# Weighted values of 16-head attention in whole float32 on TensorE's two column halves, in place of two float32r parts

## The chip, the cores and the metric

The kernel runs on the 8 NeuronCores of one Trainium2 chip, one sample of the batch on each core, with no traffic between the cores. The time is in microseconds of device time, that of the slowest core. The engines of a core have their own instruction queues: TensorE (PE, and PEld for its weight loads), VectorE (DVE), ScalarE (ACT), GpSimd (POOL) and SyncE (SP), which issues most DMAs. They meet through semaphores.

## What is computed

One Flamingo block: gated cross-attention to a context of 1601 rows, then a gated mixture of experts. What bears on the change, from the reference:

```python
q = jnp.einsum('bsd,dhf->bshf', inputs_q, Wq) + bq      # 256 queries, 16 heads of 64
k = jnp.einsum('bsd,dhf->bshf', inputs_kv, Wk) + bk     # 1601 keys
v = jnp.einsum('bsd,dhf->bshf', inputs_kv, Wv) + bv
q = q / jnp.sqrt(jnp.asarray(DH, q.dtype))
scores = jnp.einsum('bqhf,bkhf->bhqk', q, k)
probs = jax.nn.softmax(scores, axis=-1)
x = jnp.einsum('bhqk,bkhf->bqhf', probs, v)             # the weighted values
out = jnp.einsum('bqhf,hfd->bqd', x, Wo) + bo
```

All arrays are float32. After the attention come a layer norm, a router over 7 experts with the top 2, and 8 gated expert layers (one shared) of width 352.

## The kernel before

**Number formats.** TensorE takes float32r operands (a rounded float32) or float32. A product that is to be exact enough in float32r is written as three matmuls over operands split into two parts, `hi` (the rounded value) and `lo` (the rest); `split3` (L1039) does this for scores, queries and values. Transposes (against the identity `ident`) and the projection by `wo2` take plain float32.

**One head.** Loop `for n in range(H)` runs on every engine, in an order written out by hand. Per head TensorE makes 24 matmuls for the scores (2 query tiles of 128 by 4 key chunks by 3 passes), 26 transposes of the exponentials (13 key tiles by 2 query tiles) into the two banks of `T`, up to 12 matmuls for new values in bank `QO`, 3 for the next head's query, the weighted values of head n-1 into bank `PV`, and the projection of head n-2 from `o_sb`. The key tiles are 12 of 128 rows and one of 65.

**Probabilities.** ScalarE turns scores into `probs` (L538) and TensorE transposes them in groups of up to four tiles. For each group ScalarE copies the bank into the `hi` part of `probsT` (`probs_hi`, L524, and L521 for the 65-row tile), then VectorE subtracts that from the bank into the `lo` part (`probs_lo`, L750, L745), which frees the bank (`t_free`). There are 7 groups in a head.

**Values.** `values` computes the values of four heads (a quarter `q`) two key tiles at a time. ScalarE copies the bank to `vstage` (L500), GpSimd splits it into `vs` with two operations (L425, L427). The first four groups are split by ScalarE and VectorE straight from the bank (`first_values_hi`, L510, `first_values_lo`, L714). GpSimd also splits the experts' weights, in order with these.

**Weighted values.** `weighted_values(n, g)` (L1184) handles key tiles 0 to 3, 4 to 7, 8 to 11 and 12 for g = 0 to 3. For a key tile the stationary operand is `vs[..., kt, a, :, :]`, whose 128 columns are the head's 64 `hi` and 64 `lo` columns, and the 256 queries of `probsT` stream past twice, once for the `hi` and once for the `lo` part. So a head has 26 matmuls, and `PV` holds hi sums in its upper 64 partitions and lo sums in its lower 64. `wo2` holds Wo twice, on both partition halves, so the projection adds the two.

In the head loop, `weighted_values(n-1, 0)` stands between the transposes of group 5 and the projection; groups 1, 2 and 3 stand together at the end, with the query projection of the next head pair (`queries_pair`) between 2 and 3 in every second head.

Of the kernel before, what the change touches and what calls it, by code (L numbers as in the profile page):

```python
# [31 lines left out]
P = 128  # L32
# [51 lines left out]
def bank_order():  # L84
# [30 lines left out]
    for key in qo:  # L115
        if key[0] in ("qp", "qA") or key == ("V", 0, 1):
# [4 lines left out]
    return t_at, qo_at, split_at, staged_at  # L121


T_AT, QO_AT, QO_SPLIT_AT, STAGED_AT = bank_order()
# [14 lines left out]
def build(nc, x, ctx, g_xattn, g_ffn, Wq, bq, Wk, bk, Wv, bv, Wo, bo,  # L139
# [33 lines left out]
    vstage = sb("vstage", [P, 2, BANK])  # L173
# [58 lines left out]
    ev_full, ev_hi, ev_free = sem("ev_full"), sem("ev_hi"), sem("ev_free")  # L232
    v_staged, v_step, v_split = sem("v_staged"), sem("v_step"), sem("v_split")
    d_full, d_hi, d_lo = sem("d_full"), sem("d_hi"), sem("d_lo")
# [95 lines left out]
    def _(pool):  # L330
# [53 lines left out]
        pool.wait_ge(t_hi, T_AT["bias"] + 1)  # L384
# [31 lines left out]
        def split_values(q, g):  # L416
            i = STAGED_AT[("V", q, g)]
            t0, m = V_GROUPS[g]
            n = KLAST if t0 == KT - 1 else P
            part = lambda s: vs[0:n, q % 2, t0:t0 + m, :, s, :].rearrange("p t a f -> p (t a) f")  # L420
            raw = vstage[0:n, i % 2, 0:m * QH * DH].rearrange("p (t f) -> p t f", f=DH)
            pool.wait_ge(v_staged, i + 1)
            if q >= 2 and g == 0:
                pool.wait_ge(pv_done, QH * (q - 1))
            pool.tensor_tensor(part(0), raw, ones[0:n, 0:1].unsqueeze(2).to_broadcast([n, m * QH, DH]), ALU.mult).then_inc(v_step, 1)  # L425
            pool.wait_ge(v_step, i + 1)
            pool.tensor_tensor(part(1), raw, part(0).bitcast(F32), ALU.subtract).then_inc(v_split, 1)  # L427

        for q in range(H // QH):
            for g in range(0 if q else 4, len(V_GROUPS)):  # L430
                split_values(q, g)
            if q == 1:
                pool.wait_ge(wr_loaded, 32)
                pool.wait_ge(zeros, 2 + NR + 2)

                steps[0] += 1
# [4 lines left out]
            if q == 2:  # L441
                split_expert(1)
# [957 lines left out]
```

## Time and profile before

| | us |
|---|---|
| median of 3 runs | 268.83 (268.80 to 269.09) |
| the profiled execution | 268.7 |
| its span on the slowest core (core 5) | 266.9 |
| spans of the 8 cores | 262.7 to 266.9 |
| TensorE busy | 254.0 (95%) |
| VectorE busy | 207.6 (78%) |
| ScalarE busy | 175.0 (66%) |
| GpSimd busy | 108.2 (41%) |

The profiled execution took 1.8 us more than its span, which lies outside the first and the last instruction. Busy times of TensorE are modelled: a matmul's duration reaches past the point at which the next one starts, so rates are read from the starts of consecutive entries, not from durations.

### The profile page before, as it was taken

Reading aid. Unit: us, or ns where it says so; the run is one execution under the profiler, and the core shown is the slowest. Engines: PE = TensorE matmul, PEld = TensorE weight load, DVE = VectorE, ACT = ScalarE, POOL = GpSimd, SP = SyncE. Lnnn points to the kernel's source line nnn. Section 1 sums busy time; section 2 is a strip of 40 time slices with the busy share of each in tenths; the row PEclk is TensorE's granted clock in tenths of the full one; section 3 lists DMA queues with packets and bytes.
Section 4 is the critical chain, followed back from the end, with each engine's and each line's share of the span. In section 5 each row is a group of like instructions: output and inputs, shape, how many; then the busy total and the mean of one; then the engine's idle time right before and its main releaser. Section 6 shows DMA issues by size and latency. Waiting matters only on the chain.

```text
span 266.9 us, 5248 instructions; the slowest of 8 cores (262.7 to 266.9 us)
## 1 busy us (share of the span) xinstructions
PE 254.0 (95%) x1835; PEld 233.6 (88%) x1835; DVE 207.6 (78%) x520; ACT 175.0 (66%) x368; POOL 108.2 (41%) x118
## 2 busy tenths in 40 slices
PE   5799999999999999999999999999998999889995
PEld 4588789999999999999999999999986888889994
DVE  2357998878887988787879887878779799539975
ACT  2225776777677667776777777777775767446763
POOL 4179871333333545151518060615194427440000
PEclk9959999999999999999999999999999999999999
DMA  4696000000140020000000200000004020200000
GB/s 92 186 240 100 2 2 4 0 0 2 25 139 0 4 81 0 2 1 2 0 2 0 82 2 0 2 0 4 0 19 145 2 81 2 81 2 0 4 1 20
DMA packets 11657, 8.91 MB, mean 33 GB/s; under 512 B 1566, under 2 KB 11120, under 8 KB 11632
## 3 DMA queue, kind: packets, MB, share of 16 engines
q1 hardware_dynamic: 11312, 8.44, 12.3%
q8 instruction: 15, 0.25, 0.3%
q10 hardware_dynamic: 320, 0.14, 0.2%
q14 instruction: 10, 0.08, 0.1%
HBM read 8.45 MB, written 0.13 MB: 32 GB/s over the span
## 4 chain that ended last, share of the span: by engine, by line
PE 81%; DVE 7%; DMA 4%; ACT 3%; issue 1%; POOL 1%; SPq 1%; DVEq 0%; POOLq 0%
PE S L1039 25%; PE PV L1184 16%; PE T L1161 16%; PE QO L1039 9%; PE S L1320 4%; DMA ctx_raw<-in_ctx 4%; PE QO L1194 2%; DVE cmax L754 2%; PE T L1320 2%; PE PV L1352 2%; ACT probs L538 1%; DVE probsT L750 1%; PE QO L1352 1%; POOL w_over L413 1%; DVE dsum L772 1%
## 5 line engine op out<-in xcount | busy, mean ns | idle before, releaser
L1039 PE MATMUL S<-ctxT,qT 128*128 128x512 f32 (+2 forms) x384 | 90.5, 365 | 0.6 <-ACT probs L538 0.6
L524 ACT ACTIVATE probsT<-T 128x512 fp32r<-128x512 f32 x94 | 56.4, 601 | 44.2 <-PE T L1161 44.1
L754 DVE TENSOR_REDUCE cmax<-S 128x1 f32<-128x512 f32 (+2 forms) x128 | 70.2, 568 | 17.3 <-PE S L1039 15.7
L1039 PEld LDWEIGHTS S<-ctxT,qT 128*128 128x128 f32 x384 | 63.1, 194 | 7.2 <-ACT probs L538 0.8
L1161 PE MATMUL T<-ident,probs 128*128 128x128 f32 (+1 forms) x406 | 63.2, 275 | 2.2 <-DVE probsT L750 1.9
L425 POOL TENSOR_TENSOR vs<-vstage,ones 128x512 fp32r<-128x512 f32 (+1 forms) x24 | 23.2, 968 | 97.0 <-ACT vstage L500 97.0
L750 DVE TENSOR_TENSOR probsT<-T,probsT 128x512 fp32r<-128x512 f32 x94 | 62.3, 679 | 0.0
L538 ACT ACTIVATE probs<-S,shift 128x802 f32<-128x802 f32 x64 | 59.0, 929 | 0.5 <-DVE shift L768 0.2
L1184 PE MATMUL PV<-probsT,vs 128*128 128x256 f32 (+1 forms) x416 | 57.0, 284 | 0.1
L1161 PEld LDWEIGHTS T<-ident,probs 128*128 128x128 f32 (+1 forms) x406 | 48.5, 140 | 9.6 <-DVE probsT L750 2.6
L1184 PEld LDWEIGHTS PV<-probsT,vs 128*128 128x128 f32 (+1 forms) x416 | 51.4, 188 | 0.6 <-issue 0.3
L427 POOL TENSOR_TENSOR vs<-vstage,vs 128x512 fp32r<-128x512 f32 (+1 forms) x24 | 28.6, 1191 | 1.9
L1039 PE MATMUL QO<-wv_s,ctxT 128*128 128x256 f32 (+1 forms) x138 | 22.2, 294 | 0.0
L1039 PEld LDWEIGHTS QO<-wv_s,ctxT 128*128 128x128 f32 (+1 forms) x138 | 17.6, 184 | 0.0
L500 ACT ACTIVATE vstage<-QO 128x512 f32<-128x512 f32 (+1 forms) x24 | 13.5, 563 | 4.0 <-PE QO L1039 2.9
L789 DVE SCALAR_TENSOR_TENSOR x<-QO,rden,x 128x128 f32<-128x128 f32 x32 | 9.7, 345 | 5.5 <-PE QO L1194 5.4
L538 ACT ACTIVATION_READ_ACCUMULATOR probs<-S,shift 128x1 f32 x64 | 13.1, 205 | 0.0
L413 POOL TENSOR_TENSOR w_over<-w_raw,w_over 128x960 fp32r<-128x960 f32 x5 | 11.2, 2245 | 3.5 <-ACT w_over L609 2.5
L1194 PE MATMUL QO<-wo,o_sb 128*128 128x128 f32 x64 | 10.1, 281 | 0.7 <-ACT o_sb L543 0.7
L410 POOL TENSOR_TENSOR w_over<-w_raw,ones 128x960 fp32r<-128x960 f32 x3 | 5.4, 1785 | 12.8 <-PE QO L1039 6.9
L694 DVE SCALAR_TENSOR_TENSOR qp<-QO,bcol,qp 128x256 fp32r<-128x256 f32 x8 | 3.9, 483 | 7.7 <-ACT qp L483 7.7
L1205 PE MATMUL S<-ident 128*128 128x128 f32 x45 | 8.1, 343 | 1.7 <-POOL ident L335 1.7
(182 smaller groups left out, 308.9 us busy)
## 6 DMA issues: line engine op xcount, KB each, us to landing
w_raw<-in_L_ffn_routed_gate SPq DMA_DIRECT2D x7, 176.0 KB, 2.3
w_raw<-in_L_ffn_routed_up SPq DMA_DIRECT2D x7, 176.0 KB, 2.4
wo<-in_L_xattn_Wo SPq DMA_DIRECT2D x2, 512.0 KB, 11.9
w_raw<-in_L_ffn_routed_down SPq DMA_DIRECT2D x14, 64.0 KB, 2.2
ctx_raw<-in_ctx SPq DMA_DIRECT2D x3, 256.0 KB, 8.7
wq_raw<-in_L_xattn_Wq SPq DMA_DIRECT2D x1, 448.0 KB, 10.0
probs<-in_L_xattn_bk SPq DMA_DIRECT2D x1, 448.0 KB, 10.8
wk_raw<-in_L_xattn_Wk SPq DMA_DIRECT2D x1, 448.0 KB, 8.3
```

Of the source, the lines that this page charges most:

```text
L413: pool.tensor_tensor(w[:, 1, full], w_raw[:, k, full], w[:, 0, full].bitcast(F32), ALU.subtract)
L425: pool.tensor_tensor(part(0), raw, ones[0:n, 0:1].unsqueeze(2).to_broadcast([n, m * QH, DH]), ALU.mult).then_inc(v_step, 1)
L427: pool.tensor_tensor(part(1), raw, part(0).bitcast(F32), ALU.subtract).then_inc(v_split, 1)
L524: act.activation(probsT[:, n % 2, 0, kt:kt + 4, qt * P:(qt + 1) * P], bank.rearrange("p (m q) -> p m q", m=4), ACT.Copy).then_inc(signal, 1)
L538: act.activation(probs[:, u % 3, at:at + w], S[:, 2 * part:2 * part + 2, :].rearrange("p c n -> p (c n)")[:, 0:w], ACT.Exp, bias=shift[:, ...
L750: dve.tensor_tensor(part(1), bank.rearrange("p (m q) -> p m q", m=4), part(0).bitcast(F32), ALU.subtract).then_inc(signal, 1)
L754: dve.tensor_reduce(cmax[:, qt, c:c + 1], S[:, c, 0:CHUNKS[c][2]], AX.X, ALU.max).then_inc(chunk_max, 1)
L1039: last = pe.matmul(o, stationary(s), moving(m), start=start and i == 0, stop=stop and i == 2)
L1161: last = pe.transpose(bank[0:w, i * P:(i + 1) * P], probs[:, (2 * n + qt) % 3, kt * P:kt * P + w], ident[:, :])
L1184: last = pe.matmul(PV[:, 0:SQ], vs[0:w, q % 2, kt, a, :, :].rearrange("p s f -> p (s f)"), probsT[0:w, n % 2, s, kt, :], start=(kt == 0 an ...
L1194: last = pe.matmul(QO[:, t * D:(t + 1) * D], o_sb[:, n % 2, t * P:(t + 1) * P], wo2[:, n, :], start=True, stop=True)
L1320: last = pe.matmul(o[0:n, :], expert(e)[:, s, part * HID + at:part * HID + at + n], xnT[:, m, :], start=(i == 0), stop=(i == 2))
```

## The change

`vs` and `probsT` are no longer split. Both hold whole float32 values, at half the size. ScalarE copies the values from the bank straight into `vs`, for all groups; `vstage` and GpSimd's splits of it are gone, so GpSimd's splits of expert weights stand directly behind its work for the output bias. The probabilities are copied once, by VectorE, with no ScalarE step. The semaphores `v_staged`, `v_step` and `v_split` become `v_copied`, and `T_SPLIT_AT` counts the groups of `T` that are still split.

A head has 13 matmuls for the weighted values in place of 26, in float32, each with 64 stationary columns. Even key tiles write partitions 0 to 63 of `PV`, odd ones 64 to 127, and the projection by `wo2` adds the halves as before.

```diff
-    vs = sb("vs", [P, 2, KT, QH, 2, DH], F32R, attn_only)
+    vs = sb("vs", [P, 2, KT, QH, DH], F32, attn_only)
-    probsT = sb("probsT", [P, 2, 2, KT, SQ], F32R, attn_only)
+    probsT = sb("probsT", [P, 2, KT, SQ], F32, attn_only)
...
+            if q >= 2 and g == 0:
+                act.wait_ge(pv_done, QH * (q - 1))
+            act.activation(vs[0:n, q % 2, t0:t0 + m, :, :].rearrange("p t a f -> p (t a f)"), bank[0:n, 0:m * QH * DH],
+                           ACT.Copy).then_inc(signal, 1)
...
-        def probs_lo(n, g):
-            bank, signal = (drain_bank(g), d_lo) if drains(n, g) else (bank_of(("P", n, g)), t_free)
...
+        def copy_probs(n, g):
+            if drains(n, g):
+                bank, signal = drain_bank(g), d_copied
+                dve.wait_ge(d_full, list(DRAIN).index(g) + 1)
+            else:
+                bank, signal = T[:, T_AT[("P", n, g)] % 2, :], t_free
+                dve.wait_ge(t_full, T_AT[("P", n, g)] + 1)
+            if g == 0 and n >= 2:
+                dve.wait_ge(pv_done, n - 1)
...
+                dve.tensor_copy(probsT[:, n % 2, kt:kt + 4, qt * P:(qt + 1) * P],
+                                bank.rearrange("p (m q) -> p m q", m=4)).then_inc(signal, 1)
...
             for kt in range(t0, t0 + m):
                 w = KLAST if kt == KT - 1 else P
-                for s in range(2):
-                    last = pe.matmul(PV[:, 0:SQ], vs[0:w, q % 2, kt, a, :, :].rearrange("p s f -> p (s f)"),
-                                     probsT[0:w, n % 2, s, kt, :], start=(kt == 0 and s == 0), stop=(kt == KT - 1 and s == 1))
+                side = kt % 2
+                last = pe.matmul(PV[side * DH:(side + 1) * DH, 0:SQ], vs[0:w, q % 2, kt, a, :], probsT[0:w, n % 2, kt, :],
+                                 start=(kt < 2), stop=(kt >= KT - 2))
             if g == 3:
                 last.then_inc(pv_done, 1)
```

TensorE's instructions of head 4 from the last transposes of its first query tile to the next head's first scores, before. Here `T<-ident,probs` are transposes, `QO<-qp,wkT` the next query, `QO<-xnT,wq_s` the pair's query projection and `PV<-probsT,vs` the weighted values:

```order
L1161 MATMUL T<-ident,probs 128x128 x4
L1039 MATMUL QO<-qp,wkT 128x256 x3
L1161 MATMUL T<-ident,probs 128x128 x4
L1184 MATMUL PV<-probsT,vs 128x256 x16
L1039 MATMUL QO<-xnT,wq_s 128x256 x3
L1184 MATMUL PV<-probsT,vs 128x256 x2
L1039 MATMUL S<-ctxT,qT 128x512 x3
```

The same place of the changed kernel:

```order
L1093 MATMUL T<-ident,probs 128x128 x4
L971 MATMUL QO<-qp,wkT 128x256 x3
L1093 MATMUL T<-ident,probs 128x128 x4
L1115 MATMUL PV<-probsT,vs 64x256 x8
L971 MATMUL QO<-xnT,wq_s 128x256 x3
L1115 MATMUL PV<-probsT,vs 64x256
L971 MATMUL S<-ctxT,qT 128x512 x3
```

Nothing moved; 18 matmuls onto 128 partitions are 9 onto 64 each. In all there are 39 such unbroken groups in the changed program: 15 of 4 tiles, 7 of 9, 8 of 8, 8 of 1 and one of 13.

ScalarE's instructions from one second-tile exponential to the next head's, in a middle head before:

```order
L524 ACTIVATE probsT<-T 128x4x128 x2
L543 ACTIVATE o_sb<-PV 128x256
L524 ACTIVATE probsT<-T 128x4x128
L500 ACTIVATE vstage<-QO 128x512
L538 ACTIVATE probs,den<-S,shift 128x802
L538 ACTIVATE probs,den<-S,shift 128x799
L524 ACTIVATE probsT<-T 128x4x128
L521 ACTIVATE probsT<-T 65x256
L500 ACTIVATE vstage<-QO 128x512
L524 ACTIVATE probsT<-T 128x4x128
L491 ACTIVATE qT<-QO 128x256
L524 ACTIVATE probsT<-T 128x4x128
```

The same place of the changed kernel:

```order
L502 ACTIVATE o_sb<-PV 128x256
L483 ACTIVATE vs<-QO 128x512
L497 ACTIVATE probs,den<-S,shift 128x802
L497 ACTIVATE probs,den<-S,shift 128x799
L483 ACTIVATE vs<-QO 128x512
L471 ACTIVATE qT<-QO 128x256
```

The seven copies of probabilities are gone from ScalarE, and the copy of the values goes to `vs`. On VectorE the seven subtractions `probsT<-T,probsT` of a head stand as seven copies `probsT<-T` in the same places.

## Rows read from the trace of the kernel before

**Rows 1.** Cores and dies: span, mean granted TensorE clock

```profile
core 5: 266.9 us, clock 0.987
...
die 0 (median of its cores): 264.3 us, clock 0.994
die 1 (median of its cores): 265.0 us, clock 0.987
```

**Rows 2.** Page, part 1: busy time, share of the span, instructions

```profile
PE 254.0 (95%) x1835; PEld 233.6 (88%) x1835; DVE 207.6 (78%) x520; ACT 175.0 (66%) x368; POOL 108.2 (41%) x118
```

**Rows 3.** Waits of TensorE: waiter, releaser, us in total, times, longest

```profile
PE T L1161 <- DVE probsT L750: 1.9, 2, 1.3
...
PE QO L1194 <- ACT o_sb L543: 0.7, 1, 0.7
PE S L1039 <- ACT probs L538: 0.6, 1, 0.6
```

**Rows 4.** One steady head: stretch, length, busy PE, PEld, DVE, ACT, POOL, clock, DMA

```profile
114.90:127.88 12.98, 12.98 (x98) 12.01 (x97) 10.24 (x27) 9.29 (x21) 4.64 (x4) 1.00 0.01 2
```

**Rows 5.** Timeline of TensorE in that head: start us, us, what, xcount

```profile
114.20 1.10 PE L1184 MATMUL PV<-probsT,vs 128*128 128x256 f32 x8
115.14 0.65 PE L1194 MATMUL QO<-wo,o_sb 128*128 128x128 f32 x4
115.62 0.60 PE L1161 MATMUL T<-ident,probs 128*128 128x128 f32 x4
115.98 1.36 PE L1039 MATMUL S<-ctxT,qT 128*128 128x512 f32 x6
117.17 0.38 PE L1161 MATMUL T<-ident,probs 128*65 128x128 f32 x2
117.31 0.95 PE L1039 MATMUL QO<-wv_s,ctxT 128*128 128x256 f32 x6
118.10 1.28 PE L1039 MATMUL S<-ctxT,qT 128*128 128x512 f32 x6
119.21 0.60 PE L1161 MATMUL T<-ident,probs 128*128 128x128 f32 x4
119.74 0.61 PE L1039 MATMUL QO<-qp,wkT 64*128 64x256 f32 x3
120.29 0.66 PE L1161 MATMUL T<-ident,probs 128*128 128x128 f32 x4
120.70 2.36 PE L1184 MATMUL PV<-probsT,vs 128*128 128x256 f32 x18
122.89 0.39 PE L1039 MATMUL S<-ctxT,qT 128*128 128x512 f32 x1
```

**Rows 6.** Timeline of TensorE, an even head, the broken group

```profile
133.64 2.12 PE L1184 MATMUL PV<-probsT,vs 128*128 128x256 f32 x16
135.59 0.52 PE L1039 MATMUL QO<-xnT,wq_s 128*128 128x256 f32 x3
135.95 0.40 PE L1184 MATMUL PV<-probsT,vs 65*128 65x256 f32 x2
136.19 0.63 PE L1039 MATMUL S<-ctxT,qT 128*128 128x512 f32 x2
```

**Rows 7.** Timeline of TensorE at the last head

```profile
226.63 0.61 PE L1194 MATMUL QO<-wo,o_sb 128*128 128x128 f32 x4
226.99 3.29 PE L1184 MATMUL PV<-probsT,vs 128*128 128x256 f32 x26
230.96 0.68 PE L1194 MATMUL QO<-wo,o_sb 128*128 128x128 f32 x4 [0.67 <-ACT o_sb L543]
```

**Rows 8.** Page, part 5, the groups that the change touches: busy, mean ns, idle before

```profile
L524 ACT ACTIVATE probsT<-T 128x512 fp32r<-128x512 f32 x94 | 56.4, 601 | 44.2 <-PE T L1161 44.1
...
L425 POOL TENSOR_TENSOR vs<-vstage,ones 128x512 fp32r<-128x512 f32 (+1 forms) x24 | 23.2, 968 | 97.0 <-ACT vstage L500 97.0
L750 DVE TENSOR_TENSOR probsT<-T,probsT 128x512 fp32r<-128x512 f32 x94 | 62.3, 679 | 0.0
```

More of the change, by code:

```diff
@@ L115, in bank_order @@
     for key in qo:
-        if key[0] in ("qp", "qA") or key == ("V", 0, 1):
+        if key[0] in ("qp", "qA"):
             split_at[key] = count
@@ L120, in bank_order @@
             staged_at[key] = len(staged_at)
-    return t_at, qo_at, split_at, staged_at
-T_AT, QO_AT, QO_SPLIT_AT, STAGED_AT = bank_order()
+    t_split_at = {key: i for i, key in enumerate(key for key in t if key[0] != "P")}
+    return t_at, t_split_at, qo_at, split_at, staged_at
+T_AT, T_SPLIT_AT, QO_AT, QO_SPLIT_AT, STAGED_AT = bank_order()
 def freed(key):
@@ L414, in split_expert @@
             pool.tensor_tensor(w[0:n, 1, tail], w_raw[0:n, k, tail], w[0:n, 0, tail].bitcast(F32), ALU.subtract).then_inc(we_lo, 1)
[L416 to L436, printed above, removed]
-                pool.tensor_tensor(wr_bias[:, :], wr_raw[:, :], rb[:, :], ALU.mult).then_inc(pool_step, 1)
-                pool.wait_ge(pool_step, steps[0])
-                two_parts(wr[:, 0, :], wr[:, 1, :], wr_bias[:, :], ones[:, 0:NE], wr_split)
-                split_expert(0)
-            if q == 2:
-                split_expert(1)
+        pool.wait_ge(wr_loaded, 32)
+        pool.wait_ge(zeros, 2 + NR + 2)
+        steps[0] += 1
+        pool.tensor_tensor(wr_bias[:, :], wr_raw[:, :], rb[:, :], ALU.mult).then_inc(pool_step, 1)
+        pool.wait_ge(pool_step, steps[0])
+        two_parts(wr[:, 0, :], wr[:, 1, :], wr_bias[:, :], ones[:, 0:NE], wr_split)
+        split_expert(0)
+        split_expert(1)
         split_expert(2)
@@ L609, in expert_hi @@
             act.activation(w[0:n, 0, tail], w_raw[0:n, k, tail], ACT.Copy).then_inc(act_hi, 1)
-        for g in (4, *DRAIN):
-            probs_hi(H - 1, g)
         act.wait_ge(scores, 8 * H)
@@ L675, in bank_of @@
         def bank_of(key):
-            dve.wait_ge(t_hi, T_AT[key] + 1)
+            dve.wait_ge(t_hi, T_SPLIT_AT[key] + 1)
             return T[:, T_AT[key] % 2, :]
@@ L837, in _ @@
             exp_shift(n, 0)
-            if n == 0:
-                first_values_lo(0)
-                first_values_lo(1)
-            else:
-                probs_lo(n - 1, 4)
+            if n >= 1:
+                copy_probs(n - 1, 4)
                 den_reciprocal(n - 1)
-                probs_lo(n - 1, 5)
+                copy_probs(n - 1, 5)
             if n == 1:
@@ L877, in _ @@
         den_sum(n)
-        probs_lo(n, 3)
+        copy_probs(n, 3)
         den_reciprocal(n)
-        probs_lo(n, 4)
+        copy_probs(n, 4)
         den_gate(n)
         for g in DRAIN:
-            probs_lo(n, g)
+            copy_probs(n, g)
         accumulate(n - 1)
@@ L1169, in weighted_values @@
             if drains(n, last):
-                pe.wait_ge(d_lo, list(DRAIN).index(last) + 1)
+                pe.wait_ge(d_copied, list(DRAIN).index(last) + 1)
             else:
@@ L1174, in weighted_values @@
             if v in STAGED_AT:
-                pe.wait_ge(v_split, STAGED_AT[v] + 1)
-            else:
+                pe.wait_ge(v_copied, STAGED_AT[v] + 1)
+            if q == 0:
                 pe.wait_ge(ev_free, len(PV_VALUES))
-                pe.wait_ge(qo_free, freed(("V", 0, 1)))
             if g == 0 and n:
```

93 lines of the change are left out of this document (19 added, 74 removed).

## The prediction

> **What bounds the kernel now.** I read the cores first. The slowest is core 5 with a span of 266.9 us, and TensorE ran at full granted clock (2.4 GHz) nearly throughout: a mean of 0.987, and both dies within 0.3% of each other [rows 1]. No core is disturbed, so times can be read from core 5. The profiled execution took 268.7 us, 1.8 more than its span; the median is 268.83. I build the sum on 268.7 and add 0.1 at the end.
>
> TensorE is busy for 95% of the span, VectorE for 78%, ScalarE for 66% [rows 2]. A busy share is an average, so the waits come next: TensorE waits 1.9 us in all for VectorE's probability splits, in two places, 0.7 us for ScalarE's last copy of `PV`, and 0.6 us for an exponential [rows 3]. Nothing else in the 16 heads is worth naming. In a steady head of 12.98 us TensorE is busy for all 12.98, VectorE for 10.24, ScalarE for 9.29 and GpSimd for 4.64 [rows 4]. So the heads cost what TensorE's own instructions cost, one after another. Work taken from ScalarE, VectorE and GpSimd is worth only those few waits. Everything hangs on how long the new weighted values hold TensorE.
>
> **Prices on TensorE.** The ends of its matmuls are modelled, so I take the distance between starts. The 8 weighted-value matmuls at 114.20 are followed by the projection at 115.14: 0.94 us, 0.1175 each for 256 columns in float32r. The 18 at 120.70 take until 122.89: 2.19 us, which is 18 x 0.1175 plus 0.08, a small start-up that every stretch of matmuls behind transposes shows (6 matmuls from 117.31 to 118.10 take 0.79, again 0.08 more than 6 x 0.1175) [rows 5]. A head thus spends 0.94 + 2.19 = 3.13 us on weighted values, and one with the pair's queries in between the same (2.55 us less three matmuls, 0.36) [rows 6]. Sixteen heads: 50.1 us.
>
> For float32 there is the projection. Its 2 instructions per head are 4 entries in the trace, so a float32 matmul is run as two. The 4 take from 115.14 to 115.62, 0.48 us [rows 5]; at the last head they take 0.36, from 226.63 to 226.99 [rows 7], and what follows there is a stretch of float32r matmuls with its start-up of 0.08, so 0.44 in all. That is 0.11 us per entry for only 128 columns, against 0.1175 for 256 in float32r: a column costs a float32 entry about twice as much. I take T = 0.22 us for a float32 entry of 256 columns, with 0.21 (twice 256 columns at 2.4 GHz) and 0.24 (twice 0.12, from the 0.48) as bounds.
>
> **What the change removes.** 416 float32r matmuls, 50.1 us of TensorE. On ScalarE 112 copies of probabilities (94 recorded at 0.60 us [rows 8]); on GpSimd 48 splits of values; on VectorE nothing in number: seven subtractions of 0.68 us a head become seven copies. A copy of this shape on VectorE is not in the trace. ScalarE's takes 0.60 and the subtraction 0.68, so it costs between 0.60 and 0.70; VectorE has 2.7 us to spare in a head, and either value is hidden. ScalarE's copy of values goes to another tile at the same size, at no change. GpSimd's expert splits come earlier; they finish before anybody needs them now, and were 97 us idle in between [rows 8]. A bank of `T` comes free after one step in place of two, and the waits of 1.9 us [rows 3] shrink. One of them lies behind VectorE's own long operations, which stay, so I credit 0.7 us and keep 0 to 2.3 for the range.
>
> **What it adds, if the halves overlap.** 208 float32 matmuls, 416 entries of T. Entries of one half must follow one another; an entry of the other half can stream beside them. A key tile's first entry then starts beside the second entry of the tile before. In program order, k tiles take (k + 1) T: the first entry and the last have no partner. Four tiles take 5T = 1.10 us (before 0.94, +0.16). Nine tiles take 10T + 0.08 = 2.28 (before 2.19, +0.09). Where something stands between tiles 11 and 12, it is 9T + 2T + 0.08 = 2.50 (before 2.19, +0.31). The 39 unbroken groups are 15 of four, 7 of nine, 8 pairs of eight and one, and one of thirteen, which takes 14T = 3.08 against 26 x 0.1175 = 3.06. Sum: 15 x 0.16 + 7 x 0.09 + 8 x 0.31 + 0.02 = 5.5 us. In the whole of T this is 247 T; with T at 0.21 the term is 3.1, with 0.24 it is 10.5.
>
> **Going in and out.** The trace of before has no column halves, but it has a case in which TensorE uses half of its rows: the next head's query, 64 rows by 128 columns. From the four transposes at 119.21 over three such matmuls and four more transposes to 120.70 it takes 1.49 us [rows 5]. The same with full rows would be 0.36 (four transposes, 115.62 to 115.98) + 0.44 (six matmuls of 0.79 less three of 0.1175) + 0.36 = 1.16. The visit to a half-row shape costs 0.33 us. By contrast the step from float32r to the float32 projection shows at most 0.04 (0.48 against 4 x 0.11), and the transposes of only 65 columns show none. I take the half-row visit as the nearest case, since there too a smaller part of the array is addressed: 39 visits x 0.33 = 12.9 us. Bounds: 39 x 0.05 = 2, and 39 x 0.45 = 17.6.
>
> The Trainium skill says on its page "TensorEngine Tiling (Array Packing)", section "Key Properties", that a change of tiling mode drains TensorE while a change of tile within a mode does not. The query's 0.33 us [rows 5] agrees for rows; no row of before shows columns. By that rule the count is 39 visits, as in the sum; if a change of side were to drain as well, it would be 208 and the kernel far slower than any case below.
>
> **The sum.** 268.7 + 5.5 + 12.9 - 0.7 = 286.4, and 286.5 against the median. This is **slower by 17.7 us**, 6.6%. The tail keeps its shape: the last head's weighted values start at 226.99 when the projection before them is issued [rows 7], not when a copy lands, so the shorter chain of copies gains nothing there.
>
> **Rivals.** *The halves do not overlap* (the change does not do what it says). For it: nothing in the trace shows two matmuls of different tiles streaming together; every entry starts at the full distance. Against: nothing before had the chance, TensorE does keep instructions in progress side by side (its weight loads are busy for 233.6 us beside 254.0 of matmuls [rows 2]), and two float32 streams at 0.22 us each ask for no more columns per microsecond than one float32r stream at 0.1175 [rows 5]. These two reasons give overlap the larger chance. The term 247T becomes 416T: + 169 x 0.22 = 37 us, so 324 us, with bounds of 316 and 328 (T, and a cheaper way in and out).
>
> The Trainium skill, page "TensorE: Matmul & The Clock Gate", section "Part 3: Packing small matmuls — row/col tiling", gives a speedup of 2.38 for three column tiles, and so an efficiency of 0.79. No run so far shows it. As an estimate by that page two halves would bring 1.59, and 416T = 91.5 us would become 57.7 in place of 54.3: about 290 us.
>
> *Cheap way in.* The shape of the columns may change as quietly as number formats do: 39 x 0.08 = 3 us in place of 12.9, and so 277 us. For it: the 65-column transposes at 117.17 start and end at the normal distance [rows 5]. Against: 65 columns may not count as a half.
>
> *Faster.* If going in and out costs 0.03 us, if each half runs its own entries without regard to program order (4T, 10T, 8T and 2T for the groups: 224T = 49.3 us, and with 24 start-ups of 0.08 it is 51.2), and if all of TensorE's waits on the copies (1.9 + 0.6 us) go, the sum is 268.7 + 1.1 + 1 - 2.5 = 268.3, and with T at 0.21 it is 266. It turns on the price of a visit: even with T at 0.21, above 0.09 us a visit it is lost, and the nearest row shows 0.33 [rows 5].
>
> **Chances.** Overlap with dear visits 0.50 (281 to 292), overlap with cheap ones 0.15 (272 to 280), no overlap 0.25 (316 to 328), faster 0.08, no change 0.02. The prediction is that of the first, 286.5. To leave no more than 0.2 outside, the range must hold the first two and most of the third: 272 to 326. About 0.2% is what a measurement of this kernel can tell from no change; by that, faster 0.08, same 0.02, slower 0.90.
>
> **What would show it.** In the changed profile: two entries per float32 matmul, 416 in all; starts of consecutive entries in a group of nine about 0.11 us apart on average if the halves overlap (18 entries in 2.2), 0.22 if not. The distance from the transposes ahead of a group to its first entry, and from its last to what follows, adds up to the visit, 0.33 more than before. A steady head of 13.9 us without the pair's queries and 14.4 with them; with no overlap 16.3 or more. ScalarE near 115 us busy. The prediction is wrong if the steady head is under 13.3 us or over 15, if TensorE waits for VectorE's copies in every head, or if the granted clock falls.

## The result and the profile after

| | before | after |
|---|---|---|
| median, us | 268.96 (4 runs, 268.80 to 269.55) | 279.03 (4 runs, 277.96 to 279.70) |
| span of the slowest core | 266.9 (core 5) | 277.8 (core 3) |
| mean of the 8 spans | 264.7 | 273.5 |

The changed kernel is slower by 10.1 us: the ratio is 1.037, with a 95% interval of 1.032 to 1.041. The prediction was 286.5 us, in a range of 272 to 326.

The spans and granted clocks of the cores, after (the counterpart of [rows 1]):

```profile
core 3: 277.8 us, clock 0.982
core 4: 276.7 us, clock 0.979
die 0 (median of its cores): 273.1 us, clock 0.993
die 1 (median of its cores): 272.6 us, clock 0.999
```

No die is disturbed here, and the medians below leave out the few runs in which one took longer at a lower granted clock. The slowest core is one whose first data came late (its first wait, below), so the steady heads are the place to look.

Busy time of each engine from the page of after, and the groups that the change touched (line, engine, operation, operands, count; busy us, mean ns; idle before and its releaser):

```profile
PE 265.0 (95%) x1835; PEld 214.0 (77%) x1835; DVE 206.7 (74%) x516; ACT 117.0 (42%) x256; POOL 56.5 (20%) x70
...
L1093 PE MATMUL T<-ident,probs 128*128 128x128 f32 (+1 forms) x406 | 63.0, 275 | 1.4 <-DVE probsT L688 1.4
L688 DVE COPY probsT<-T 128x512 f32<-128x512 f32 x94 | 62.3, 679 | 0.0
L1115 PE MATMUL PV<-probsT,vs 128*64 128x256 f32 (+1 forms) x416 | 57.1, 388 | 0.7 <-DVE probsT L688 0.7
...
L483 ACT ACTIVATE vs<-QO 128x512 f32<-128x512 f32 (+1 forms) x25 | 14.1, 564 | 64.6 <-PE QO L971 64.6
```

ScalarE has gone from 175.0 to 117.0 us and GpSimd from 108.2 to 56.5 against [rows 2], and nothing of that shows in the time, because TensorE is still busy for 95% of a longer span. VectorE's plain copy takes 0.68 us, just as much as the subtraction that it replaced. The 416 entries of the weighted values are there.

The waits of TensorE, after, to be held against [rows 3] (us in total, times, longest):

```profile
PE T L1002 <- DMA ctx_raw<-in_ctx: 3.9, 1, 3.9
...
PE T L1093 <- DVE probsT L688: 1.4, 2, 1.0
PE PV L1115 <- DVE probsT L688: 0.7, 1, 0.7
PE QO L1125 <- ACT o_sb L502: 0.7, 1, 0.7
```

One head after, from projection to projection without and with the pair's queries (us, then busy us of each engine and the granted clock); [rows 4] is the same view of before:

```profile
175.87:189.36 13.49, 13.49 (x98) 10.77 (x96) 10.18 (x26) 5.62 (x13) 0.00 (x0) 1.00 0.01 2
162.00:175.87 13.87, 13.87 (x97) 10.71 (x95) 10.54 (x26) 5.54 (x14) 0.00 (x0) 1.00 0.00 1
```

TensorE fills the head to the last tenth of a microsecond, as before, at the full clock. The second window begins 0.43 us inside its head, so that head is 14.30 us (it is of kind A in the table below, one quarter further on).

The steady part of the program repeats every four heads (the values of four heads are made together). The distances from projection to projection in its second such quarter, read from the slowest core's trace, serve for all runs below. Kinds A and C are the heads with the pair's queries and have three groups of weighted values, B and D have two:

| us | A | B | C | D | sum |
|---|---|---|---|---|---|
| before | 13.28 | 12.97 | 13.00 | 12.15 | 51.40 |
| after | 14.23 | 13.52 | 13.85 | 12.83 | 54.43 |

TensorE's timeline of such a stretch, after (start, us, what, count), answers to [rows 5] and, in its first rows, to [rows 6]:

```profile
166.79 0.66 PE L1093 MATMUL T<-ident,probs 128*128 128x128 f32 x4
167.38 1.95 PE L1115 MATMUL PV<-probsT,vs 128*64 128x256 f32 x16
169.25 0.61 PE L971 MATMUL QO<-xnT,wq_s 128*128 128x256 f32 x3
169.79 0.65 PE L1115 MATMUL PV<-probsT,vs 65*64 65x256 f32 x2
170.37 0.98 PE L971 MATMUL S<-ctxT,qT 128*128 128x512 f32 x3
...
174.86 1.08 PE L1115 MATMUL PV<-probsT,vs 128*64 128x256 f32 x8
175.87 0.71 PE L1125 MATMUL QO<-wo,o_sb 128*128 128x128 f32 x4
176.42 0.60 PE L1093 MATMUL T<-ident,probs 128*128 128x128 f32 x4
...
181.63 2.38 PE L1115 MATMUL PV<-probsT,vs 128*64 128x256 f32 x18
183.93 0.96 PE L971 MATMUL S<-ctxT,qT 128*128 128x512 f32 x3
```

Eight entries (4 tiles) hold TensorE for 1.01 us (0.94 before), 18 for 2.30 (2.19), 16 for 1.87 (1.95), and the two of the lone 65-row tile for 0.58 (0.24). So inside the groups of four tiles and more little was lost. The rest is lost at their edges: four transposes ahead of a group now take 0.59 us to its first entry in place of 0.41, and the projection behind one takes 0.55 in place of 0.48.

Matched entry by entry from start to start, on the slowest core of each, the weighted values take 3.6 us more, the entry ahead of each group 4.7 more and the one behind it 3.5 more, each summed over the 39 groups: 11.8 us. A wait of 0.73 for VectorE inside the last group comes on top. Everything else together is 1.7 us shorter, which gives the 10.9 us between the two spans.

### The profile page after: what moved, and what is told of

It is laid out like the page before. It is cut to its first block, busy times and chain, and to the rows that moved or that the text cites. A ratio compares the mean times of both kernels' runs of the same rounds, so it can differ in the third digit from the quotient of the medians.

```text
span 277.8 us, 5061 instructions; the slowest of 8 cores (270.6 to 277.8 us)
## 1 busy us (share of the span) xinstructions
PE 265.0 (95%) x1835; PEld 214.0 (77%) x1835; DVE 206.7 (74%) x516; ACT 117.0 (42%) x256; POOL 56.5 (20%) x70
## 4 chain that ended last, share of the span: by engine, by line
PE 85%; DVE 4%; DMA 3%; issue 2%; ACT 1%; POOL 1%; SPq 1%; DVEq 0%; POOLq 0%
PE S L971 26%; PE PV L1115 17%; PE T L1093 16%; PE QO L971 10%; PE S L1251 4%; DMA ctx_raw<-in_ctx 3%; PE QO L1125 3%; PE T L1251 2%; DVE cmax L693 2%; PE PV L1283 2%; PE QO L1283 1%; PE PV L971 1%; DVE probsT L688 1%; POOL w_over L412 1%; DVE rden L719 1%
## 5 line engine op out<-in xcount | busy, mean ns | idle before, releaser
L971 PE MATMUL S<-ctxT,qT 128*128 128x512 f32 (+2 forms) x384 | 91.9, 369 | 0.0
L688 DVE COPY probsT<-T 128x512 f32<-128x512 f32 x94 | 62.3, 679 | 0.0
L1115 PE MATMUL PV<-probsT,vs 128*64 128x256 f32 (+1 forms) x416 | 57.1, 388 | 0.7 <-DVE probsT L688 0.7
L1115 PEld LDWEIGHTS PV<-probsT,vs 128*64 128x64 f32 (+1 forms) x416 | 28.4, 136 | 17.6 <-issue 3.6
L483 ACT ACTIVATE vs<-QO 128x512 f32<-128x512 f32 (+1 forms) x25 | 14.1, 564 | 64.6 <-PE QO L971 64.6
L471 ACT ACTIVATE qT<-QO 128x256 fp32r<-128x256 f32 x15 | 5.8, 385 | 29.2 <-PE QO L971 29.2
L1125 PEld LDWEIGHTS QO<-wo,o_sb 128*128 128x128 f32 x64 | 8.3, 190 | 6.5 <-issue 6.5
L1125 PE MATMUL QO<-wo,o_sb 128*128 128x128 f32 x64 | 11.3, 298 | 0.7 <-ACT o_sb L502 0.7
L409 POOL TENSOR_TENSOR w_first<-w_raw,ones 128x960 fp32r<-128x960 f32 x1 | 1.8, 1787 | 43.6 <-DMA w_raw<-in_L_ffn_shared_down 43.6
L502 ACT ACTIVATE o_sb<-PV 128x256 f32<-128x256 f32 x16 | 6.2, 385 | 8.5 <-PE PV L1115 8.5
## 6 DMA issues: line engine op xcount, KB each, us to landing
wo<-in_L_xattn_Wo SPq DMA_DIRECT2D x2, 512.0 KB, 10.9
```

The source lines that it names most:

```text
L483: act.activation(vs[0:n, q % 2, t0:t0 + m, :, :].rearrange("p t a f -> p (t a f)"), bank[0:n, 0:m * QH * DH], ACT.Copy).then_inc(signal, 1)
L688: dve.tensor_copy(probsT[:, n % 2, kt:kt + 4, qt * P:(qt + 1) * P], bank.rearrange("p (m q) -> p m q", m=4)).then_inc(signal, 1)
L971: last = pe.matmul(o, stationary(s), moving(m), start=start and i == 0, stop=stop and i == 2)
L1115: last = pe.matmul(PV[side * DH:(side + 1) * DH, 0:SQ], vs[0:w, q % 2, kt, a, :], probsT[0:w, n % 2, kt, :], start=(kt < 2), stop=(kt >= K ...
L1125: last = pe.matmul(QO[:, t * D:(t + 1) * D], o_sb[:, n % 2, t * P:(t + 1) * P], wo2[:, n, :], start=True, stop=True)
```

## The experiments

**Is there overlap?** `e1_one_half` sends all tiles to the same half. `e2_full_width` does that and gives the stationary operand 128 columns (the head's own and its neighbour's), so that the array is never divided. Only the head's own 64 partitions of the result are copied on.

```diff
 # e1, against the changed kernel
-                side = kt % 2
+                side = 0
...
-                                 start=(kt < 2), stop=(kt >= KT - 2))
+                                 start=(kt == 0), stop=(kt == KT - 1))
 # e2, against the changed kernel
+                pair = vs[0:w, q % 2, kt, a // 2 * 2:a // 2 * 2 + 2, :].rearrange("p a f -> p (a f)")
-                last = pe.matmul(PV[side * DH:(side + 1) * DH, 0:SQ], vs[0:w, q % 2, kt, a, :], probsT[0:w, n % 2, kt, :],
-                                 start=(kt < 2), stop=(kt >= KT - 2))
+                last = pe.matmul(PV[:, 0:SQ], pair, probsT[0:w, n % 2, kt, :], start=(kt == 0), stop=(kt == KT - 1))
```

> The changed kernel with every key tile on partitions 0 to 63 of PV; the other half of o_sb is zero and stays zero. Theory: the two halves stream together, which is why the changed kernel's entries come in pairs 7 ns apart. Then all 416 float32 entries follow one another at about 0.216 us, 89.9 us in place of 224 slots of 0.216 (48.4 us), the 39 ways in and out stay: 279 + 41 = 320 us. Rival: the pairs come from something else (two entries of one matmul, or a defect of the record): the same 279 us.

> As the kernel with one half, but the stationary operand is 128 columns wide (the values of a head and of its neighbour), so no half of the array is ever addressed and only this head's 64 partitions of PV are copied. Theory: a way in and out of the 64-column shape costs about 0.30 us, 39 times, 12 us; without it the kernel takes 320 - 12 = 308 us, and a float32 entry still 0.216. Rival: the price belongs to the number format, float32 behind float32r, and not to the shape: 320 us, like the one half.

Measured: 317.8 us and 306.3 us, one run each, both 2 us under what was expected; the quarter takes 64.81 us (16.78, 16.15, 16.42, 15.46) and 61.46 (15.82, 15.48, 15.45, 14.71). The group of nine tiles in `e1_one_half`, in a timeline of TensorE:

```profile
141.37 4.10 PE L1118 MATMUL PV<-probsT,vs 128*64 128x256 f32 x18
```

4.10 against the 2.38 above. The start of a group, cut so that the window ends 0.07 us (after, first row) or 0.13 us (`e1_one_half`, second row) behind the first entry:

```profile
181.63 0.44 PE L1115 MATMUL PV<-probsT,vs 128*64 128x256 f32 x2
```

```profile
141.37 0.43 PE L1118 MATMUL PV<-probsT,vs 128*64 128x256 f32 x1
```

With two halves two entries are under way inside the time of one; with one half there is one. The trace has the starts to the nanosecond. Within a group of nine of the changed kernel they are, in us from the first, next to those with one half:

```
two halves  0  .007  .267 .274  .483 .490  .699 .705 ... 1.562 1.569  1.778  1.998   next instruction at 2.305
one half    0  .267  .483  .698  .914  1.130 1.346 1.562 ...          3.504  3.724   next instruction at 4.032
```

A float32 entry of 256 columns takes 0.216 us of its half, and two halves run side by side at no loss. `e1_one_half` against `e2_full_width` also gives the price of a visit, that is, of one unbroken group of half-width entries: same order, same number of entries, but a stationary operand of 128 columns, so that the array is not divided. By the two times it is (317.8 - 306.3) / 39 = 0.29 us, by the quarters, which leave the start of the program out, (64.81 - 61.46) / 10 = 0.33 us. Entry by entry the two traces differ by 0.34 us at 36 of the 39 groups, whether of one tile or of nine, by 0.29 at two and by 0.14 at the last: 13.0 us in all. So the price goes with the group and not with its entries. It is not one of float32 behind float32r either, since `e2_full_width` has that too.

**Which rule sets the start of an entry?** Call the 0.216 us of an entry a slot. The prediction took program order as binding: a tile's first entry pairs with the second entry of the tile before, so k tiles take k + 1 slots. The starts above say otherwise (18 entries in 10 slots, of which the odd ninth tile has two alone), but in that order both rules agree to within a slot. `e3_two_by_two` takes the halves two tiles at a time. If an entry could not overtake, four entries of one half would stand ahead of four of the other, and almost nothing would overlap.

```diff
-                side = kt % 2
+                side = kt // 2 % 2
...
-                                 start=(kt < 2), stop=(kt >= KT - 2))
+                                 start=(kt in (0, 2)), stop=(kt >= KT - 2))
```

> The changed kernel with two key tiles in a row on each half (tiles 0, 1 on the first, 2, 3 on the second, and so on). Theory A: an entry starts as soon as its half is free, however many entries of the other half stand before it: the time stays at 279 us, and a group of four tiles keeps 4 slots. Theory B: TensorE looks only one matmul ahead, so the second tile of a half holds back the other half's first: a group of four takes 6 slots in place of 4, and a group of nine about 14 in place of 10, (15 x 2 + 15 x 4) x 0.216 = 19 us more, 298 us.

Measured: 280.3 us, one run. Its group of nine:

```profile
127.57 2.38 PE L1115 MATMUL PV<-probsT,vs 128*64 128x256 f32 x18
```

The same 2.38 us as with alternating tiles, and a quarter of 54.67 us against 54.43. The first two entries of a group, now of tiles 0 and 2, start 13 ns apart, though three more entries for the first half stand between them in the program. The order within a group does not matter up to this distance: entries are not held back by an earlier one for the other half. By slots of 0.216 us the program's groups take 4, 8, 10, 2 and 14 slots, 224 in all, where the prediction counted 247.

**Can the number of visits be cut?** `e4_merged` makes all 13 tiles of a head in one group at its end, 16 visits in place of 39. `e8_merged_late` adds to it that the projection moves behind the next transposes. `e5_pair_last` is the small version: only the pair's queries move, from between tiles 11 and 12 to behind tile 12, which leaves 31 visits.

```diff
 # e4
-                weighted_values(n - 1, 0)
...
-                weighted_values(n - 1, 1)
-                weighted_values(n - 1, 2)
             if n % 2 == 0 and n // 2 + 1 < NP:
                 queries_pair(n // 2 + 1)
...
-                weighted_values(n - 1, 3)
+                for g in range(4):
+                    weighted_values(n - 1, g)
 # e5
-                weighted_values(n - 1, 1)
-                weighted_values(n - 1, 2)
+                for g in range(1, 4):
+                    weighted_values(n - 1, g)
             if n % 2 == 0 and n // 2 + 1 < NP:
                 queries_pair(n // 2 + 1)
...
-                weighted_values(n - 1, 3)
```

> The changed kernel with all 13 tiles of a head in one unbroken group at the end of the head, behind the pair's query projection: 16 ways in and out in place of 39, the same 224 slots. Theory: 23 x 0.30 = 7 us less, 272 us, still above the kernel before. Rival 1: the price goes with the tiles and not with the visits: 279 us. Rival 2: PV is complete later against the copies and the transposes, and TensorE waits for VectorE's copies in each head, 0.3 us or more a head: 277 us or above.

> The kernel with one unbroken group of 13 tiles, which took 290.2 us, with the projection of head n-2 one place later, behind the four transposes that followed it. Theory: there TensorE waits 0.9 us in each head ahead of the projection because bank QO is still being copied by ScalarE, work that the weighted values of tiles 0 to 3 had covered before; the transposes (0.36 us) cover part of it: 15 x 0.36 = 5.4 us less, 285 us. Rival: the wait is for the copy of PV and moves with the projection or VectorE's chain to the next exponential gets longer: 290 us.

> The changed kernel with the pair's query projection (and the two single pieces of work of heads 1 and 3) behind the weighted values of key tile 12 in place of ahead of it, so that tiles 4 to 12 form one unbroken group in every head: 31 ways in and out in place of 39, and the bank QO is not asked for earlier than before. Theory: 8 x 0.30 = 2.4 us less, 276.6 us. Rival: ScalarE's exponential behind the pair's copy comes later by 0.6 us, and the next head's third score chunk waits for it: the gain is lost, 279 us or more.

`e4_merged` took 290.2 us (4 runs; ratio to before 1.079, 1.075 to 1.083), so it is slower by 11 us where 7 were to be won. TensorE's waits, and what stands in a steady head:

```profile
PE QO L1125 <- issue: 8.2, 12, 0.7
PE QO L971 <- DVE qT L650: 2.1, 6, 0.3
```

```profile
124.51 0.95 PE L971 MATMUL QO<-wv_s,ctxT 128*128 128x256 f32 x6
126.19 0.68 PE L1125 MATMUL QO<-wo,o_sb 128*128 128x128 f32 x4 [0.73 <-issue]
126.71 0.60 PE L1093 MATMUL T<-ident,probs 128*128 128x128 f32 x4
...
145.58 0.66 PE L1093 MATMUL T<-ident,probs 128*128 128x128 f32 x4
146.59 0.62 PE L971 MATMUL QO<-xnT,wq_s 128*128 128x256 f32 x3 [0.35 <-DVE qT L650]
147.13 3.24 PE L1115 MATMUL PV<-probsT,vs 128*64 128x256 f32 x26
```

ScalarE's side of it:

```profile
125.49 0.60 ACT L483 ACTIVATE vs<-QO 128x512 f32<-128x512 f32 x1 [4.05 <-PE QO L971]
```

The projection writes bank `QO`, which ScalarE must first empty of new values. The copy ends at 126.09 and the projection starts at 126.19. The page calls the wait "issue", since no semaphore event is tied to it, but the row of ScalarE shows what ended. In the changed kernel the weighted values of tiles 0 to 3 stood in that place for 1.01 us and covered the copy. They were taken from the place where they hid something. The pair's queries lost their cover in the same way and wait for `qT` (0.35). `e8_merged_late` moved the projection back behind four transposes. It took 292.1 us (one run). Its quarter is 57.63 us (15.15, 14.17, 15.11, 13.20), that of `e4_merged` 57.41 (15.14, 14.19, 14.62, 13.46): the head of kind D gained 0.26, that of kind C lost 0.49, and A and B did not change, although four transposes of 0.36 us now stood in the hole. The trace shows what took the place of the wait: those transposes now wait themselves, for the copy by which VectorE frees their bank of `T`.

```profile
PE T L1093 <- DVE probsT L688: 11.0, 15, 1.2
```

In the head of kind B they start at 126.03 us, 0.05 behind the end of that copy, and the projection at 126.52. My 285 fell, and the rival, 290, which named VectorE's chain as one of two causes, was nearer. The weighted values had covered two copies, one of ScalarE and one of VectorE.

`e5_pair_last` took 276.9 us (3 runs, 276.8 to 277.4; ratio to before 1.033, 1.025 to 1.040), near the 276.6 that was expected, but not for the whole reason. In the quarter, kinds A and C went from 14.23 and 13.85 to 14.08 and 13.69, 0.15 and 0.16 each, which is 1.2 us for eight visits. The rest of the 2.1 between the two medians is not the visits'; the ratios to before, 1.037 and 1.033, are 1.1 us apart, and their intervals overlap. The visit did give its price: from the first entry of tile 4 to the next transposes 3.46 us pass in place of 3.80. But the six score matmuls behind those transposes take 1.38 (to 115.90) in place of 1.20 (to 118.28). The changed kernel and `e5_pair_last`, then ScalarE in the latter:

```profile
117.08 1.35 PE L971 MATMUL S<-ctxT,qT 128*128 128x290 f32 x6
```

```profile
114.52 1.54 PE L971 MATMUL S<-ctxT,qT 128*128 128x290 f32 x6
```

```profile
114.03 0.92 ACT L497 ACTIVATE probs<-S,shift 128x799 f32<-128x799 f32 x1
```

The fourth of the six starts at 115.10, behind the exponential that ends at 114.95. That is the rival's wait, and it took half of the price back.

**What else moved: VectorE beside GpSimd.** The heads in which TensorE had waited for VectorE were not the same before and after. Before, in head 14, on all eight cores (VectorE's, GpSimd's and TensorE's timelines, one fence each):

```profile
201.01 2.08 DVE L772 TENSOR_TENSOR dsum<-den 128x2 f32<-128x2 f32 x1
203.01 0.45 DVE L754 TENSOR_REDUCE cmax<-S 128x1 f32<-128x290 f32 x1
```

```profile
200.81 2.25 POOL L413 TENSOR_TENSOR w_over<-w_raw,w_over 128x960 fp32r<-128x960 f32 x1
```

```profile
204.11 0.66 PE L1161 MATMUL T<-ident,probs 128*128 128x128 f32 x4 [1.31 <-DVE probsT L750]
```

A sum of two columns takes 0.15 us elsewhere (for instance at 225.74); here it takes 2.08, ends when GpSimd's subtraction ends, and delays the copies behind it. After, GpSimd's expert splits come earlier. The same happens, for 1.7 us, in head 5 of four of the eight cores (the expectations below call it head 4), and in the last head of all eight, for 1.5 us, to the small `rden` product. Core 3:

```profile
89.64 1.74 DVE L711 TENSOR_TENSOR dsum<-den 128x2 f32<-128x2 f32 x1
...
236.90 1.52 DVE L719 TENSOR_SCALAR rden<-drec,tg 128x2 f32<-128x2 f32 x1
238.33 1.27 DVE L688 COPY probsT<-S 128x512 f32<-128x512 f32 x2
```

```profile
89.11 2.25 POOL L412 TENSOR_TENSOR w_spare<-w_raw,w_spare 128x960 fp32r<-128x960 f32 x1
...
236.17 2.22 POOL L412 TENSOR_TENSOR w_over<-w_raw,w_over 128x960 fp32r<-128x960 f32 x1
```

```profile
92.41 0.66 PE L1093 MATMUL T<-ident,probs 128*128 128x128 f32 x4 [0.97 <-DVE probsT L688]
...
239.66 1.51 PE L1115 MATMUL PV<-probsT,vs 128*64 128x256 f32 x10 [0.73 <-DVE probsT L688]
```

The Trainium skill has this rule on its page "SBUF — State Buffer", section "SBUF: two separate sides": a VectorE operation with two inputs in SBUF and a GpSimd operation that reads SBUF exclude each other for the whole instruction. The trace agrees for `dsum` (0.15 to 2.08 us beside GpSimd's 2.25). Two experiments change nothing but the form of that sum, to a reduction over one operand:

```diff
-            dve.tensor_tensor(dsum[:, n % 2, :], den[:, n % 2, :, 0], den[:, n % 2, :, 1], ALU.add).then_inc(den_step, 1)
+            dve.tensor_reduce(dsum[:, n % 2, :], den[:, n % 2, :, :], AX.X, ALU.add).then_inc(den_step, 1)
```

> The changed kernel with the sum of the two denominators made by a reduction over one operand in place of an addition of two operands (VectorE, 2 results per partition). Theory: a VectorE instruction with two SBUF operands stands still while GpSimd works on an expert's weights; in head 4 of the changed kernel this makes the sum 1.7 us long on some cores and TensorE wait 1.1 us. With one operand the sum stays at 0.15 us and the slowest core gains 1.1 us: 278 us. The gating (rden) still stands still beside GpSimd in head 3 and in the last head. Rival: VectorE waits for something else there, the sum stays long: 279 us.

> The same edit of the sum in the kernel before. There the sum is 2.1 us long in head 14 on every core, beside GpSimd's 2.2 us long subtraction of expert weights, and TensorE waits 1.5 us. Theory: 0.15 us for the sum, and 1.5 us less: 267.5 us, faster than both kernels. Rival: the next VectorE instruction (the gating) stands still in its place, or the wait is not GpSimd's: 269 us.

In the changed kernel: 278.4 us (4 runs; ratio 1.038, 1.031 to 1.045). In the kernel before: 267.9 (12 runs) beside 268.9 (14 runs), a ratio of 0.998, 0.995 to 1.001. The long `dsum` is gone from all cores of both. In the kernel before the place in head 14 takes 1.47 us less, 0.40 come back behind it, and the distances of the two projections there go from 13.03 and 12.20 to 11.96 and 11.91. That the form of this one operand pair makes the stall is shown. From the first projection to the fifteenth each of the eight cores took 174.8 to 175.1 us, in place of 176.2 to 176.6, so that stretch is faster. That the whole kernel is faster is likely (the median says 0.9 us) but the interval holds no change. `rden` still stalls, for up to 1.8 us; nothing was tried on it.

**The price of half rows, paid before and after.** The 0.33 us on which the prediction rested came from the query over 64 rows [rows 5]. The test is to take it away, in both kernels: each head of a pair gets its own copy of the pair's queries, with zeros in the other head's 64 rows. To make room, some small tiles of the kernel before moved into memory that others had left (not shown).

```diff
 # e9 (kernel before), e11 (changed kernel); e10 is e9 with the reduction above
-            act.activation(qp[:, 0, :], QO[:, 0:SQ], ACT.Identity, bias=bcol[:, p:p + 1]).then_inc(qo_hi, 1)
+            act.activation(qp_part(0, 0, slice(0, DH)), QO[0:DH, 0:SQ], ACT.Identity, bias=bcol[0:DH, p:p + 1])
+            act.activation(qp_part(1, 0, slice(DH, P)), QO[DH:P, 0:SQ], ACT.Identity, bias=bcol[DH:P, p:p + 1]).then_inc(qo_hi, 1)
...
-            split3(bank[:, 0:SQ], lambda s: wkT[rows, s, p, :], lambda m: qp[rows, m, :], ready=ready).then_inc(signal, 1)
+            split3(bank[:, 0:SQ], lambda s: wkT[:, s, p, :], lambda m: qp_part(a, m), ready=ready).then_inc(signal, 1)
 # e12, against e10
-            act.activation(qp_part(1, 0, slice(DH, P)), QO[DH:P, 0:SQ], ACT.Identity, bias=bcol[DH:P, p:p + 1]).then_inc(qo_hi, 1)
...
+            dve.tensor_scalar(qp_part(1, 0, slice(DH, P)), QO[DH:P, 0:SQ], bcol[DH:P, p:p + 1], None, ALU.add).then_inc(qp_own, 1)
```

> The kernel before, with one change: the product of a head's query with Wk, three matmuls of 64 rows, is made with 128 rows. Each head of a pair has its own copy of the pair's queries in which the other head's 64 rows are zero, so that the sum over 128 rows is the same. ScalarE's and VectorE's copies of a pair's queries become two instructions of 64 rows each instead of one of 128. No column halves anywhere. Theory A: leaving and entering the full array shape costs what the timeline of the kernel before showed, 0.33 us a visit, and it is paid by TensorE, which sets the time: 15 visits x 0.33 = 5.0 us, so 264 against 269, and the stretch from the four transposes over the three matmuls to the next four is 1.16 us instead of 1.49. Theory B: the 0.33 is something of this one place (the first use of freshly copied queries, or the weights' source), and stays: 269, with a stretch of 1.49. In between, near 266, if the two smaller copies delay the pair's first head.

> The kernel of the run with full rows, with VectorE's sum of the denominators also taken as a reduction over one operand (as in the two runs of that edit). If the two savings lie at different places of TensorE's chain they add: 5.0 and 1.1 us, so 263 against 269. If the full rows only move the collision to another head, 264.

> The changed kernel (column halves), with the head's query made over 128 rows in the same way. Theory A: the visits to half rows and to half columns are two prices that add; taking the 15 visits to half rows away gives back 15 x 0.33 = 5.0 us: 274 against 279. Theory B: the visits to half columns stand so near that part of the price is shared (the query stands one group of transposes ahead of the group of nine tiles), and less than 3 us comes back: 276 to 279.

| run | median, us | ratio to before |
|---|---|---|
| e9 | 268.7 (10 runs) | 0.998 (0.996 to 1.001) |
| e10 | 268.6 (10 runs) | 0.999 (0.997 to 1.000) |
| e11 | 275.9 (4 runs) | 1.025 (1.020 to 1.030) |

The visit is gone: in `e9_full_rows` the query and the four transposes to each side take 1.16 us where they took 1.49. Kinds B and D went from 12.97 and 12.15 us to 12.61 and 11.80, 0.36 and 0.35 each. Yet the time stayed, within what can be measured, and so did that of `e10_full_rows_reduce`, for which I had expected 263. The reduction had nothing left to win there: the distance to the projection in head 14, 13.03 us before, is 11.57 in `e9_full_rows` and in `e10_full_rows_reduce` alike, so the collision had already moved off that place. Kinds A and C, in which ScalarE copies a pair's queries, went from 13.28 and 13.00 to 13.78 and 13.45. ScalarE in such a head, before and then in `e9_full_rows`:

```profile
109.92 0.48 ACT L483 ACTIVATE qp<-QO,bcol 128x256 fp32r<-128x256 f32 x1 [0.72 <-PE QO L1039]
110.30 0.92 ACT L538 ACTIVATE probs<-S,shift 128x799 f32<-128x799 f32 x1
```

```profile
137.47 0.47 ACT L492 ACTIVATE qp<-QO,bcol 64x256 fp32r<-64x256 f32 x1 [0.72 <-PE QO L1052]
137.95 0.47 ACT L493 ACTIVATE qp<-QO,bcol 64x256 fp32r<-64x256 f32 x1
138.44 0.93 ACT L548 ACTIVATE probs<-S,ctx_raw 128x799 f32<-128x799 f32 x1
```

And TensorE's wait in the same run:

```profile
PE S L1052 <- ACT probs L548: 2.7, 8, 0.7
```

(In this run `shift` lies in `ctx_raw`.) Half the rows cost the whole time of a copy, the exponential starts 0.97 us behind the first copy in place of 0.38, and the next scores wait for it. In the changed kernel, where ScalarE is busy for only 5.6 us of a head, the same edit gave 3.1 us: B and D went from 13.52 and 12.83 to 13.22 and 12.50, while A and C stayed (14.23 and 13.81). There too score matmuls behind the exponential take longer, three of them 0.70 us in place of 0.49 in kind A. That lies between the two theories, 274 and 276. The last run gives the second copy to VectorE:

> The kernel of e10 (the kernel before, queries over 128 rows, denominators as a reduction), with the two copies of a pair's queries made side by side: ScalarE writes the rounded rows of the first head, VectorE those of the second (tensor_scalar), and VectorE then the two remainders as before. In the run with full rows the heads with an odd place lost 0.36 us each (12.97 to 12.61, 12.89 to 12.63), but those with an even place took 0.3 to 0.6 us more (13.28 to 13.78, 13.00 to 13.45): ScalarE's two copies of 64 rows took 0.47 us each, as much as the one of 128 rows, so its exponential started 0.47 us later and TensorE's next scores waited for it (2.7 us in 8 waits). Theory A: that wait is what gave the saving back; with one copy less on ScalarE the even places come to 12.7 to 13.0 and the kernel to 264 (15 visits x 0.33 and 1.1 against 269). Theory B: the even places wait for something else that the full rows bring (the bank of the queries held until VectorE's last copy), which stays or grows: 267 to 269.

Measured: 266.9 us (6 runs, 266.5 to 267.5), a ratio of 0.991 (0.988 to 0.994). This beats both kernels, by 2.1 us and not by the 5 that were expected. From the first projection to the fifteenth the cores took 172.8 to 173.0 us, 3.5 less than before, of which the reduction alone had given 1.4; but on the slowest core the first projection starts at 52.1 us in place of 50.2. B and D keep their gain (12.63, 11.79). A and C come back to 13.41 and 12.98, where 12.7 to 13.0 were expected, and TensorE waits for VectorE instead, 3.1 us in eight heads:

```profile
PE T L1178 <- DVE probsT L767: 3.1, 8, 1.1
```

So theory A was right about the wait and wrong about the amount: the chain moved on to VectorE, whose three small copies now stand ahead of a split of probabilities.

## Why the prediction was right, and where it missed

- **What bounds the kernel: right.** TensorE filled the steady heads before and after, and 58 us less on ScalarE and 52 less on GpSimd were worth only waits.
- **T = 0.22 us for a float32 entry of 256 columns: right.** It is 0.216, which over 224 entries' time is 0.9 us less.
- **The halves overlap: right**, and fully: `e1_one_half` shows what they save, 317.8 against 279.0 us. Two entries side by side take the time of one, a speedup of 2.0. The estimate made from the Trainium skill's page "TensorE: Matmul & The Clock Gate", section "Part 3: Packing small matmuls — row/col tiling" (1.59 for two halves, 290 us in all) is not what these runs show.
- **The slots: the step that failed.** "In program order, k tiles take (k + 1) T" was wrong. Each half starts its own entries without regard to program order (`e3_two_by_two`), so an even k takes kT and an odd one (k + 1) T. That is 224 slots, as in the rival that I called faster, and not 247: 23 slots of 0.22, or 5.1 us too much. Slots and visits together were to cost 18.4 us and cost 11.8; of the 6.6 between them the slots are 5.1 and T's last digit 0.9.
- **The price of a visit: right.** 0.33 us, taken from the half-row query; 0.34 at nearly every group by `e1_one_half` against `e2_full_width`, 13.0 us in all, and the 0.6 us that the sum leaves over are all that 39 visits and their start-ups were off. That half the columns cost what half the rows cost was argued from nearness alone, so the close fit is partly luck. The neighbour chosen for the price holds it too when it is taken away (0.36 and 0.35 a head in `e9`). It is also what decides: the rival "faster" needed visits under 0.09 us.
- **The waits on the copies: undersized.** I credited 0.7. From core 5 before to core 3 after 3.9 us went (0.55 and 0.62 in head 0, 0.76 in head 1, 1.47 in head 14 and 0.5 behind it), and 1.7 came new, 0.6 in head 4 and 1.1 in head 5. The 1.47 was no wait for a long operation of VectorE's own, as I had put it, but one that stood still beside GpSimd.
- **The tail keeps its shape: wrong by 0.9 us.** From the last head's weighted values to the projection it took 3.97 us [rows 7] and takes 4.87 after. A wait of 0.73 for VectorE, on every core, is most of it, and it stands behind `rden`, 1.52 us beside GpSimd in place of 0.21. That this collision made the wait is read from the rows and wasn't tried.
- **Steady heads:** 13.9 us without and 14.4 with the pair's queries were forecast for the heads of [rows 4] and [rows 6] (kinds B and C), and 13.52 and 13.85 came. ScalarE's 115 us came as 117.

Put together, from one slowest core to the other: 11.80 + 0.73 in the tail - 3.90 + 1.73, and 0.51 for all the rest, make the 10.9 us between the spans of 266.9 and 277.8. The medians are 10.1 apart. That the two cores compare so well is partly luck, since the spans of the cores of one run differ by 4 to 7 us, by when their first data came: TensorE waited 3.9 us for the context on core 3 after, and 3.5 in three places on core 5 before, so that both start their first scores at nearly the same time, at 14.8 and 15.0 us.

The forecast, 286.5, was 7.5 us too high: 5.1 of that is the rule on slots and 0.9 the size of T. With both put right the same sum gives 280.5.

## What to carry to other kernels

Dividing the array is cheap per entry and dear per visit: two half-width streams run at the rate of two, but each way in and out of a divided shape cost TensorE 0.34 us here, so it pays only in long unbroken groups. Count the visits and not only the instructions, and before moving work together ask what its old place covered. An engine with time to spare is not the same as an engine with nothing late: in `e9_full_rows` one more copy of 0.47 us on ScalarE, and one on VectorE, ahead of what TensorE waits for took back 0.8 us in each head in which they stood.

## What the runs showed of the hardware that was not expected

- Two float32 entries for different column halves start 7 ns apart, and an entry starts as soon as its own half is free, even if three entries for the other half that stand ahead of it in the program have not started (2.38 us for nine tiles in either order).
- The way in and out costs the same 0.34 us for a group of one tile and of nine. It is felt on both sides of a group of half-width entries: from the start of the last transpose ahead of it to its second pair 0.47 us pass, where a transpose and a pair elsewhere take 0.11 + 0.22; its last entry takes 0.308 in place of 0.216, and the projection's first entry behind it 0.213 in place of 0.112.
- A VectorE sum of two SBUF operands of 2 columns takes 0.15 us or 2.08, depending on whether GpSimd is in a subtraction of 960 columns; as a reduction over one operand it doesn't.
- A copy of 64 rows on ScalarE takes as long as one of 128 (0.47 and 0.48 us for 256 columns).
